# New call orders on four engines behind the gating stage of a fused linear-attention and routed-attention kernel

## What was changed

The calls behind the gating stage come in another order on POOL, ScalarE, VectorE and TensorE. Every call is the same as before and made as often. The whole diff:

```diff
@@ -468,39 +468,39 @@
             w3_low(0)
             w3_low(1)
             w3_low(2)
+            w3_low(3)
             y_add(0, 0)
-            w3_low(3)
             y_add(0, 1)
             y_add(0, 2)
             y_add(0, 3)
+            y_add(1, 0)
             y_join(0)
-            y_add(1, 0)
-            eo_low()
             y_add(1, 1)
-            chain_carry(2)
             y_add(1, 2)
-            chain_carry(3)
             y_join(1)
             qk_low(0)
+            chain_carry(2)
+            eo_low()
+            chain_carry(3)
+            y_add(2, 0)
             add_carries()
-            y_add(2, 0)
+            y_add(2, 1)
             qk_low(1)
-            y_add(2, 1)
             y_add(2, 2)
             y_join(2)
             y_add(3, 0)
+            y_add(3, 1)
             qk_low(2)
-            y_add(3, 1)
             y_add(3, 2)
             last_sum_s()
+            qk_low(3)
             mixed_low(0, 0)
-            qk_low(3)
             mixed_low(0, 1)
-            residual()
             mixed_low(1, 0)
             mixed_low(1, 1)
             mixed_low(2, 0)
             mixed_low(2, 1)
+            residual()
 
         @block.scalar
         def _(act):
@@ -633,33 +633,33 @@
             w3_high(0)
             w3_high(1)
             gate_exp()
+            elu_exp(0)
             w3_high(2)
-            elu_exp(0)
             elu_relu(0)
+            w3_high(3)
+            y_scale(0, 1)
+            y_scale(0, 2)
             elu_exp(1)
             elu_relu(1)
-            y_scale(0, 1)
-            keep_weights()
-            y_scale(0, 2)
-            k_tokens()
-            w3_high(3)
-            place_k(0)
             y_scale(0, 4)
             y_scale(0, 5)
+            y_scale(0, 7)
+            keep_weights()
+            y_scale(1, 1)
+            y_scale(1, 3)
+            y_scale(1, 5)
+            k_tokens()
+            eo_high()
+            y_scale(1, 7)
+            place_k(0)
             place_k(1)
             place_k(2)
-            y_scale(0, 7)
-            y_scale(1, 1)
-            y_scale(1, 3)
+            qk_high(0)
             cast_future()
-            eo_high()
-            y_scale(1, 5)
-            y_scale(1, 7)
-            qk_high(0)
+            qk_high(1)
             y_scale(2, 1)
             y_scale(2, 3)
             y_scale(2, 5)
-            qk_high(1)
             keep_qk(0)
             y_scale(2, 7)
             y_scale(3, 1)
@@ -668,22 +668,22 @@
             keep_qk(1)
             probs_out(0)
             y_scale(3, 5)
+            y_scale(3, 6)
             qk_high(2)
-            y_scale(3, 6)
             soft_exp(1)
             keep_qk(2)
+            probs_out(1)
+            qk_high(3)
             mixed_high(0, 0)
-            probs_out(1)
+            soft_exp(2)
             mixed_high(0, 1)
-            qk_high(3)
-            soft_exp(2)
             keep_qk(3)
+            probs_out(2)
             mixed_high(1, 0)
             mixed_high(1, 1)
-            probs_out(2)
             soft_exp(3)
+            mixed_high(2, 0)
             keep_values()
-            mixed_high(2, 0)
             probs_out(3)
             mixed_high(2, 1)
 
@@ -1011,27 +1011,27 @@
             total_weight()
             invert_total()
             routing_weights()
-            values()
             y_add(0, 0)
             elu(0)
+            values()
+            y_add(0, 3)
             elu(1)
-            place_k(3)
-            y_add(0, 3)
             y_add(0, 6)
             y_add(1, 0)
             y_add(1, 2)
             y_add(1, 4)
+            y_add(1, 6)
+            y_add(2, 0)
+            place_k(3)
+            y_finish(0)
             mask_states(0)
-            y_finish(0)
             mask_states(1)
+            y_add(2, 2)
+            y_finish(1)
             mask_scores(0)
             mask_scores(1)
-            y_add(1, 6)
             mask_scores(2)
             mask_scores(3)
-            y_add(2, 0)
-            y_add(2, 2)
-            y_finish(1)
             y_add(2, 4)
             y_add(2, 6)
             y_add(3, 0)
@@ -1039,31 +1039,31 @@
             y_add(3, 2)
             y_add(3, 4)
             y_finish(2)
+            mix(0, 0)
             row_max(1)
-            mix(0, 0)
             mix(0, 1)
+            y_add(3, 7)
+            last_sum_v()
             la_guard(0)
             la_inverse(0)
-            y_add(3, 7)
-            last_sum_v()
             y_finish(3)
+            row_max(2)
+            mix(1, 0)
+            mix(1, 1)
+            invert_sums(0, 3)
             la_values(0)
-            row_max(2)
             la_guard(1)
             la_inverse(1)
-            mix(1, 0)
-            mix(1, 1)
             la_values(1)
             row_max(3)
-            invert_sums(0, 3)
-            invert_sums(3, 4)
             mix(2, 0)
             mix(2, 1)
+            invert_sums(3, 4)
             mix(3, 0)
             mix(3, 1)
             mix(3, 2)
+            mix(3, 3)
             add_residual()
-            mix(3, 3)
             output(0)
             output(1)
             output(2)
@@ -1332,45 +1332,44 @@
             warm(8)
             gate_logits()
             project(0)
+            y(0, 0)
             project(1)
-            project(2)
-            y(0, 0)
-            weights_transpose()
             y(0, 1)
             y(0, 2)
+            project(2)
+            weights_transpose()
             y(0, 3)
-            k_to_tokens()
             y(0, 4)
             y(0, 5)
-            states(0)
-            states(1)
             y(0, 6)
             y(0, 7)
+            k_to_tokens()
             y(1, 0)
             y(1, 1)
             y(1, 2)
             y(1, 3)
             y(1, 4)
-            linear_scores(0)
-            linear_scores(1)
             y(1, 5)
             y(1, 6)
-            linear_scores(2)
             y(1, 7)
-            linear_scores(3)
-            la_before(0)
             y(2, 0)
+            states(0)
+            states(1)
             y(2, 1)
             y(2, 2)
             y(2, 3)
+            linear_scores(0)
+            linear_scores(1)
+            linear_scores(2)
+            linear_scores(3)
             y(2, 4)
             y(2, 5)
+            y(2, 6)
             qk_transpose(0)
-            y(2, 6)
             y(2, 7)
             y(3, 0)
+            soft_scores(0)
             y(3, 1)
-            soft_scores(0)
             y(3, 2)
             y(3, 3)
             y(3, 4)
@@ -1378,32 +1377,33 @@
             qk_transpose(1)
             y(3, 5)
             y(3, 6)
+            attend(0)
+            soft_scores(1)
             y(3, 7)
-            soft_scores(1)
-            attend(0)
+            la_before(0)
             la_within(0)
             la_before(1)
             la_within(1)
             qk_transpose(2)
+            probs_transpose(1)
             la_before(2)
-            probs_transpose(1)
             soft_scores(2)
+            attend(1)
             la_within(2)
             la_before(3)
             la_within(3)
-            attend(1)
             qk_transpose(3)
+            probs_transpose(2)
             add_pairs(0, 0)
             soft_scores(3)
-            probs_transpose(2)
+            attend(2)
+            val_transpose()
             add_pairs(0, 1)
-            val_transpose()
-            attend(2)
+            add_pairs(1, 0)
             probs_transpose(3)
             project_values()
-            add_pairs(1, 0)
+            attend(3)
             add_pairs(1, 1)
-            attend(3)
             add_pairs(2, 0)
             add_pairs(2, 1)
             add_pairs(3, 0)
```

## The computation

```python
xn = layernorm(x)                                  # per core: 512 tokens x 128
# linear attention, 16 heads of 8
q, k, v = elu(xn@Wq+bq)+1, elu(xn@Wk+bk)+1, xn@Wv+bv
s, z = cumsum(k v^T), cumsum(k)                    # over tokens
la = (q s) / (q z + 1e-6) @ Wo + bo
# routed attention: 16 experts, one head of 64
rw = gating(xn)                                    # 512 x 16 routing weights
q, k, v = (sum_e rw[:, e] * (xn @ proj[e]) for proj in (q_proj, k_proj, v_proj))
attn = softmax(causal(q k^T / 8)) v
ffn = sum_e (attn * rw[:, e]) @ o_proj[e]
out = x + la + ffn
```

## Where the time went without the edit

| what | before |
|---|---|
| median of 3 runs (lowest to highest) | 61.51 us (60.38 to 61.8) |
| the profiled execution's own time | 60.26 us |
| its span (slowest core, core 3) | 58.5 us |
| TensorE matmul busy | 51.5 us (88%) |
| VectorE busy | 40.8 us (70%) |
| ScalarE busy | 35.4 us (60%) |
| GpSimd busy | 43.7 us (75%) |
| share of the chain that ended last | PE 34%, POOL 31%, issue 11%, DVE 8%, DMA 6%, ACT 4% |
| POOL adds of scaled blocks (L404), 13 of them | 13.3 us busy, 2.9 us idle before |
| POOL corrections of the expert weights (L394), 4 | 6.5 us busy |
| TensorE scores of the linear attention (L1175), 32 matmuls | 4.1 us busy |

### Its profile

The page is one execution under the profiler, slowest core; times in us unless marked ns, Lnnn a source line. Parts: engine busy times, 40 slices in busy tenths (PEclk is TensorE's granted clock), DMA queues, the critical chain, the costliest instruction groups (busy, mean ns, idle before and its releaser), DMA issues.

```text
span 58.5 us, 1883 instructions; the slowest of 8 cores (57.5 to 58.5 us)
## 1 busy us (share of the span) xinstructions
PE 51.5 (88%) x748; PEld 38.2 (65%) x748; DVE 40.8 (70%) x124; ACT 35.4 (60%) x85; POOL 43.7 (75%) x50
## 2 busy tenths in 40 slices
PE   3993999999989699999999899999946999999930
PEld 3973576368556554888864356568734799999920
DVE  1919994896990056899778958879969973508930
ACT  1705067679899997845608868896933996730000
POOL 6942996999127999999999998939893999492000
PEclk9999999999999999999999999999999999999998
DMA  0487899993343374236799996000000000000023
GB/s 0 129 139 130 238 290 284 315 374 127 106 141 91 71 109 58 41 53 143 230 234 227 205 234 126 0 0 0 17 0 0 0 11 0 0 0 11 0 68 111
DMA packets 6057, 6.31 MB, mean 108 GB/s; under 512 B 2448, under 2 KB 4112, under 8 KB 6048
## 3 DMA queue, kind: packets, MB, share of 16 engines
q1 hardware_dynamic: 5904, 6.08, 42.7%
q10 hardware_dynamic: 144, 0.10, 0.5%
HBM read 5.33 MB, written 0.59 MB: 101 GB/s over the span
## 4 chain that ended last, share of the span: by engine, by line
PE 34%; POOL 31%; issue 11%; DVE 8%; DMA 6%; ACT 4%; POOLq 0%
POOL acc_s L404 18%; PE out_ps L1308 7%; DMA x<-x_in 6%; POOL acc_s L411 5%; PE g_ps L1318 3%; POOL qk_parts L422 3%; POOL w_lo L394 3%; DVE qkv L913 3%; PE g_ps L1106 2%; PE g_ps L1079 2%; PE g_ps L1080 2%; PE y_ps L1079 2%; PE g_ps L1081 2%; PE y_ps L1081 2%; PE y_ps L1294 2%
## 5 line engine op out<-in xcount | busy, mean ns | idle before, releaser
L404 POOL TENSOR_TENSOR acc_s<-acc_s,y_tmp 128x384 f32<-128x384 f32 x13 | 13.3, 1021 | 2.9 <-ACT y_tmp L587 2.4
L587 ACT ACTIVATE y_tmp<-y_ps,rw 128x192 f32<-128x192 f32 x26 | 9.4, 418 | 3.3 <-PE y_ps L1081 3.3
L892 DVE SCALAR_TENSOR_TENSOR acc_v<-y_ps,rw,acc_v 128x192 f32<-128x192 f32 x22 | 7.9, 405 | 4.7 <-PE y_ps L1081 4.7
L1079 PE MATMUL y_ps<-w_hi,xt_hi 128*128 128x384 f16 x32 | 10.5, 328 | 0.8 <-POOL w_lo L394 0.5
L1081 PE MATMUL y_ps<-w_hi,xt_lo 128*128 128x384 f16 x32 | 10.4, 326 | 0.0
L1080 PE MATMUL y_ps<-w_lo,xt_hi 128*128 128x384 f16 x32 | 10.4, 326 | 0.0
L437 POOL TENSOR_TENSOR mixed_lo<-mixed,mixed_hi 128x512 f16<-128x512 f32 x6 | 6.9, 1160 | 0.8 <-ACT mixed_hi L612 0.8
L394 POOL TENSOR_TENSOR w_lo<-stage,w_hi 128x768 f16<-128x768 f32 x4 | 6.5, 1643 | 0.9 <-ACT w_hi L531 0.9
L1091 PE MATMUL y_ps<-warm_bf 128*32 128x128 bf16 x48 | 5.6, 312 | 0.9 <-POOL warm_bf L361 0.9
L1091 PEld LDWEIGHTS y_ps<-warm_bf 128*32 128x32 bf16 x48 | 4.9, 145 | 1.1 <-POOL warm_bf L361 0.9
L1079 PEld LDWEIGHTS y_ps<-w_hi,xt_hi 128*128 128x128 f16 x32 | 3.1, 98 | 3.8 <-DVE acc_v L892 1.1
(11 more groups left out here) (167 smaller groups left out, 128.7 us busy)
## 6 DMA issues: line engine op xcount, KB each, us to landing
rw_spread<-rw_rows SPq DMA_DIRECT2D x4, 512.0 KB, 10.7
stage<-w_in SPq DMA_DIRECT2D x4, 384.0 KB, 8.4
out_pack<-out_pack_in SPq DMA_DIRECT2D x1, 722.0 KB, 10.5
v_rows<-v_ones SPq DMA_DIRECT2D x1, 288.0 KB, 2.4
v_blocks<-v_rows SPq DMA_DIRECT2D x4, 72.0 KB, 3.5
x<-x_in SPq DMA_DIRECT2D x2, 128.0 KB, 3.6
lin_pack<-lin_pack_in SPq DMA_DIRECT2D x1, 256.0 KB, 5.5
q_groups<-q_t SPq DMA_DIRECT2D x4, 64.0 KB, 2.0
```

The costliest lines, as they stand in the source:

```text
L404: g.tensor_tensor(acc_s[:, i, :, :], acc_s[:, i, :, :], y_tmp[:, count % TMP, :, :], ALU.add)\
L587: a_.activation(dst, bank[:, u * W3:(u + 1) * W3], ACT.Copy, scale=rw[:, i, 2 * p + u:2 * p + u + 1]).then_inc(y_read["S"], 1)
L892: v.scalar_tensor_tensor(out=acc_v[:, i, u, :], in0=y, scalar=weight_of, in1=acc_v[:, i, u, :], op0=ALU.mult, op1=ALU.add)\
L1079: t_.matmul(dst, lh, rh, start=True, stop=False)
```

## Measured

The kernel now needs 1.5% less time.

The median went from 60.73 us (60.3 to 64.18, 20 runs) to 60.22 us (59.11 to 61.63, 20 runs). The ratio of the two kernels is 0.9847, with a 95% interval of 0.9801 to 0.9893: faster by 1.5%, about 0.9 us. A ratio here is taken from those executions alone in which neither die of four cores was held back at a lower clock (6 of the 20 of the changed kernel), and so it is not the ratio of the two medians, which is 0.992. The predicted 59.0 us with its range of 57.7 to 60.7 us holds the time, but the expected gain was 2.0 us, and the likeliest outcome by the prediction, faster by over 2% (0.63), did not come. That the range holds the time says little: it is 3.0 us wide, more than the gain that it was to forecast.

The account below looks back on a forecast made before the run. GpSimd (POOL), 75% busy, was taken to bound the kernel up to the last fused projection; 1.7 + 0.2 + 0.3 = 2.2 us, less 0.2 us, gave 58.3 or 59.5 us by baseline, taken as 59.0 us (57.7 to 60.7 us).

Parts of the forecast that it names:

- POOL's start: First scaled blocks on GpSimd: fourth weight correction fills 2.37 us idle, 0.7 us given back; last sum ends 1.7 us earlier.
- POOL's later wait: Third qk correction on GpSimd: its 0.89 us wait for the cast ends, cancelled against state and score matmuls run together.
- The last y_finish: VectorE after the last sum: its 1.50 us moves as far as the sum and is perhaps 0.2 us shorter.
- The tail: Last sum to the end, through the last tile's softmax: moves with the sum, plus 0.3 us.
- an earlier attend(2): TensorE near the end: about 1 us earlier as probs_out(2) goes ahead of two mixed_high; counted as 0.3 us.
- the pair products: TensorE near the end: they only change places, so only 0.3 us was counted there.
- unseen waits: Whole kernel, no place named: 0.2 us taken off the summed gain of 2.2 us.

## Afterwards

### Why the prediction was right in its sign and half right in its size

**The main cause of the measured outcome.** The kernel is 1.5% faster (ratio 0.9847, 0.9801 to 0.9893) because of the late orders (on TensorE from the first qk_transpose on, on POOL from the first add of the last tile on), and not more because the early ones (weight casts, first blocks, state and score matmuls) lost on TensorE, in the slowest core, what they gave POOL. With the late orders put back the kernel took 1.0051 (1.0001 to 1.0102) of the time of before, so that they are worth 2% (1% by the medians of all executions) and the early ones by themselves nothing. The early orders do make the typical core 0.6 us faster (58.2 to 57.6 us), but leave the slowest one where it was (58.9 us in both). There the first block, now behind one projection instead of three, finds TensorE waiting for POOL's first weight correction (0.2 to 0.9 us in six of the eight cores) while the granted clock is at 1.2 GHz, and in four of the eight it stays there to 14.6 us or longer, in one to beyond 16 us. With the first block alone put back behind the second projection the kernel took 0.9761 (0.9667 to 0.9855) of before. Six small matmuls in that wait brought the kernel to 0.9647 (0.9579 to 0.9716) of before, and the cores with a mean clock below 0.95 from 76 of 160 down to 2 of 48.

**POOL's start.** The prediction said that the fourth weight correction fills POOL's 2.37 us of idle time, with 0.7 us given back as a new wait, and that the last sum ends 1.7 us earlier by this alone. The correction did fill it, the new waits were 0.45 and 0.65 us, and the sum ended 1.5 us earlier in the slowest core and 1.6 us in the mean. The number was near, but this step was too large: with only the fourth cast and correction put back the sum ended 0.6 us later (41.4 instead of 40.8 us in the mean; 0.8 us without the cores held at half rate to beyond 14 us) and the time was 0.9943 of before. Nor does the step work alone. With the fourth cast and correction moved and nothing else, the kernel took 64.82 us instead of 60.84 us: in one core VectorE's two elu instructions went from 0.7 us to 1.58 and 2.03 us beside POOL, and TensorE stood 2.88 us for the second. I had seen that the elu pair moves on ScalarE, and had not asked what VectorE's part of it costs while POOL works, nor what TensorE waits for behind it.

**POOL's later wait.** The prediction let the end of the 0.89 us wait ahead of the third qk correction cancel against the state and score matmuls now run together. The wait did not end, it shrank: 0.55 us of it stand one call earlier. With the late orders put back the 0.89 us came again, and the last sum ended at 41.0 us in the mean, 0.2 us later than in the changed kernel (0.7 us without the cores held at half rate to beyond 14 us). So of the 1.6 us the cast and the correction have 0.6 us and the late orders 0.2 us. The other 0.8 us, a difference and not a measurement of its own, fall to the rest of the early orders, which the prediction had put at nothing. Without the cores held at half rate the three shares are 0.8, 0.7 and 0.7 us of 2.2 us. All of this is from one execution of each kernel.

**The last y_finish.** The prediction took 0.2 us off its 1.50 us. It took 0.56 us in six cores and 0.49 us in the two others: 0.94 us less, or more. The instruction reads and writes SBUF only; it had run beside POOL's mixed_low, and now no POOL instruction is beside it. With the late orders put back it took 1.33 to 1.50 us. This term was mis-sized by a factor of more than four. The Trainium skill, GPSIMD Engine Reference, section Specifications, says that POOL's SBUF interfaces are shared with VectorE, with contention for VectorE instructions that have two SBUF inputs; the trace agrees, with 1.50 us beside POOL and 0.56 us alone.

**The tail.** The prediction let the end of the kernel follow the last sum and the last y_finish one to one and counted 0.3 us more, for an earlier attend(2). This step failed. The copies ahead of attend(2) and attend(3) did come 2.5 and about 1.5 us earlier in the mean, but the end only 1.3 us. From the last sum to the end the mean core takes 15.9 us instead of 15.7 us, and the slowest 16.7 us, though y_finish(3) gave 0.94 us. TensorE's pauses inside la_within (0.3 to 1.1 us for the last one, in all eight cores) used to stand ahead of a wait of 0.45 to 0.90 us for POOL, and now no wait hides them. With the last transpose taken ahead of the last la_before and la_within, and so of the pause, the copy behind it came 2.6 us after the last sum instead of 3.4 us, and the end gave 0.5 us of that back, at a ratio of 0.9832 (0.9707 to 0.9958), no gain that the interval can show. The last stretch belongs to TensorE's queue, as the prediction said of the pair products; it had not carried that over to the time ahead of them.

**The granted clock.** The prediction did not speak of it, and called its 0.2 us for unseen waits enough. In the kernel before, a short stretch at 1.2 GHz cost nothing: in its profile the cores with a mean clock of 0.97 (57.5, 58.4 and 57.9 us) and of 1.00 (57.7 to 58.5 us) ended alike. TensorE waited for POOL at y(0, 6) in all of them, 0.47 to 0.54 us, and from the end of that wait every core took 38.0 to 38.1 us to its end. A longer stretch cost little: in the executions that enter the ratio, its cores with a mean clock below 0.95 took 58.5 us on average and those at 1.00 58.2 us. In the changed kernel the three slowest cores (58.0, 57.9 and 57.8 us) are those whose products ran at half rate longest, to 14.8, 15.9 and 16.0 us. They are also the three whose first block starts latest, at 11.8 to 11.9 us against 10.9 to 11.5 us, and a fourth core, at half rate to 14.6 us but with its first block at 10.9 us, ended at 56.3 us. So what the clock costs is read from the run with the six matmuls and not from this list.

### What to carry to other kernels

When an engine's idle time is filled, ask which engine binds next, and look for that engine's disturbances that the old wait had been hiding: here pauses of up to 1.1 us and a clock at half rate, both of them free or nearly so before. A new wait on TensorE in a stretch at 1.2 GHz can cost more than its own length on the slowest of many cores (waits of 0.1 to 0.9 us here, and six matmuls put there gave 1.2 us), and a few matmuls that do nothing can be cheaper than the wait. Before an instruction of POOL is moved, list what VectorE does on SBUF alone at that time, and who waits for it.

### What the runs showed of the hardware

- VectorE's instructions with both inputs in SBUF stretched up to three times beside POOL: from 0.68 us to 1.58 and 2.03 us (elu, 128x512), from 0.56 to 1.50 us (y_finish, 128x384). Those that read PSUM did not: the pairs of 128x192 block reads take 0.73 or 0.74 us with POOL busy beside them, and with POOL idle too.
- The clock's records are not complete. Core 5 of the changed kernel has a mean granted clock of 1.000, and yet its products of 384 columns start 0.3 us apart at 11.3 us, and 0.16 us apart from 13.4 us on. So the counts of cores by mean clock given above are lower bounds. The Trainium skill, TensorE: Matmul & The Clock Gate, section Seeing it yourself, warns that the recorded clock events are unreliable on trn2; the trace agrees, by these starts.
- TensorE pauses 0.3 to 1.1 us inside the long run of small la_within matmuls with nothing to wait for, in both kernels and at nearly the same place of the call order. With the last transpose taken ahead of the last la_within, where TensorE then waited for POOL, no core paused in that la_within any more. What the pause is was not tried.
